# A second home for turned sums, a spread of output tiles 11 to 13, products of zeros in an early stage, and block-wise waits in a Trainium2 attention kernel

**Trace summary.** How to read it: one execution, slowest core, us unless ns; L and a number is a source line. 1 busy time by engine, 2 the same in 40 slices (tenths; PEclk the granted TensorE clock), 3 DMA queues, 4 the chain that set the end, 5 groups by cost and what they waited for, 6 DMA issues and landing times.

```text
span 493.1 us, 7575 instructions; the slowest of 8 cores (488.9 to 493.1 us)
## 1 busy us (share of the span) xinstructions
PE 459.5 (93%) x2362; PEld 221.4 (45%) x2362; DVE 211.8 (43%) x431; ACT 147.8 (30%) x326; POOL 100.3 (20%) x86
## 2 busy tenths in 40 slices
PE   5799999999989989999999999999999996993996
PEld 1235865555434434444444444444443442441442
DVE  5429978677774323213485913024132141130111
ACT  4444787555330021133233123222212221111001
POOL 0001221128962343400200202000002020002220
PEclk9999999999999999999999999999999997997899
DMA  7994799901108959530586598202116042026311
GB/s 194 335 319 194 225 311 264 252 20 21 24 2 188 279 109 242 163 85 2 155 208 186 107 200 149 54 1 34 38 39 143 1 118 70 1 43 149 100 51 43
DMA packets 68838, 63.11 MB, mean 128 GB/s; under 512 B 57376, under 2 KB 57504, under 8 KB 68032
## 3 DMA queue, kind: packets, MB, share of 16 engines
q1 hardware_dynamic: 63904, 44.22, 35.6%
q0 software_dynamic: 4896, 18.42, 12.8%
HBM read 42.76 MB, written 8.39 MB: 104 GB/s over the span
## 4 chain that ended last, share of the span: by engine, by line
PE 71%; DMA 7%; SPq 7%; POOL 7%; issue 3%; DVE 2%; ACT 1%; DVEq 0%; POOLq 0%; ACTq 0%
PE bank L507 19%; PE bank L470 18%; PE bank L539 11%; PE bank L457 11%; PE bank L531 9%; DMA xnT<-wqk 4%; SPq L825 4%; DMA pxt<-pxn 3%; POOL xn L878 3%; SPq L780 2%; POOL xn L875 2%; POOL xn L881 2%; PE bank L372 2%; PE bank L429 1%; DVE weff L772 1%
## 5 line engine op out<-in xcount | busy, mean ns | idle before, releaser
L470 PE MATMUL bank<-xnT,qT 128*128 128x512 bf16 (+1 forms) x528 | 116.8, 369 | 0.7 <-ACT qT L587 0.4
L686 DVE TENSOR_REDUCE negm<-bank 128x1 f32<-128x512 f32 (+1 forms) x72 | 47.4, 660 | 127.9 <-PE bank L470 110.7
L507 PE MATMUL bank<-xn,xs 128*128 128x512 bf16 x400 | 93.0, 383 | 0.0
L597 ACT ACTIVATE pr<-bank,negm 128x512 bf16<-128x512 f32 (+1 forms) x72 | 48.0, 666 | 146.0 <-DVE negm L686 145.7
L470 PEld LDWEIGHTS bank<-xnT,qT 128*128 128x128 bf16 x528 | 51.4, 98 | 58.4 <-issue 1.3
L531 PE MATMUL bank<-weff,xnT 128*128 128x512 bf16 x256 | 60.0, 379 | 1.2 <-DVE weff L772 1.2
L507 PEld LDWEIGHTS bank<-xn,xs 128*128 128x128 bf16 x400 | 39.6, 99 | 47.4 <-issue 2.2
L888 POOL DMA_DIRECT2D out<-xr x15 | 8.8, 584 | 245.6 <-DVE xr L736 240.1
L457 PE MATMUL bank<-xnT,m_sb 128*128 128x512 bf16 (+1 forms) x320 | 57.9, 336 | 0.2 <-issue 0.2
L736 DVE TENSOR_TENSOR xr<-bank,xr 128x512 f32<-128x512 f32 x32 | 22.0, 691 | 84.0 <-PE bank L539 68.8
L539 PE MATMUL bank<-wv_sb,pxt 128*128 128x512 bf16 x128 | 33.9, 419 | 15.0 <-DMA pxt<-pxn 14.0
(11 more groups left out here) (78 smaller groups left out, 361.6 us busy)
## 6 DMA issues: line engine op xcount, KB each, us to landing
xnT<-xall SPq DMA_DIRECT2D x18, 512.0 KB, 7.1
xr<-xown POOLq DMA_DIRECT2D x16, 512.0 KB, 4.8
out<-xr POOLq DMA_DIRECT2D x15, 512.0 KB, 4.0
xs<-xall SPq DMA_DIRECT2D x14, 512.0 KB, 6.3
xn<-wqk SPq DMA_DIRECT2D x8, 512.0 KB, 11.0
xnT<-wqk SPq DMA_DIRECT2D x8, 512.0 KB, 18.0
xn<-wker SPq DMA_DIRECT2D x4, 1024.0 KB, 14.9
wv_sb<-wvT POOLq DMA_DIRECT2D x2, 1024.0 KB, 17.2
```

Source lines behind the costliest of these rows:

```text
L470: mm = t.matmul(ps_s[n % 2][:, 0:w], q_of(p)[:, cc * 512 + (p % 4) * 128:cc * 512 + (p % 4 + 1) * 128], tokens_T[:, b, cc, 0:w], start=(cc ...
L507: mm = t.matmul(ps_px[h][:, :], prob[:, k * 128:(k + 1) * 128], xn[:, L * C + h * 512:L * C + (h + 1) * 512], start=(L == 0), stop=(last a ...
L597: s.activation(out=pr[n % 8][:, 0:w], in_=ps_s[n % 2][:, 0:w], func=AF.Exp, bias=negm[p % 2][:, b:b + 1], scale=1.0, accum_out=lsum[p % 2] ...
L686: v.reduce_max(negm[p % 2][:, b:b + 1], ps_s[n % 2][:, 0:w], axis=AX.X, negate=True).then_inc(v_mx, 1)
```

**Old kernel.**

| what | value |
| --- | --- |
| median of 3 runs | 495.14 us (494.8 to 495.26) |
| profiled execution | 494.64 us |
| its span, slowest core (core 1) | 493.1 us |
| spans of the 8 cores | 488.9 to 493.1 us |
| TensorE (PE) busy | 459.5 us (93%) |
| VectorE / ScalarE / GpSimd busy | 211.8 / 147.8 / 100.3 us |
| busy share of the 16 DMA engines, 10 to 40 us | 0.89 to 1.02 |
| last matmuls on TensorE | end at 489.8 us |
| mean granted clock of TensorE, core 1 | 0.983 |

**Task.**

```python
# x: [4, 4096, 1024] float32
xn = layernorm(x)
# attention, causal, one head of width 1024
q, k, v = xn @ Wq.T, xn @ Wk.T, xn @ Wv.T
attn = softmax(where(causal, q @ k.T / 32, -inf))
# ffn: kernel rounded to int4 steps, plus a rank-16 term
w = clip(round(kernel / s), -8, 7) * s        # s = max|kernel| / 7
x = x + attn @ v + xn @ w + bias + (xn @ a) @ b
```

**Modification.** Sums of odd tiles from 9 on are turned into the memory of the two buffers `ptb`, even ones into `pxt_last`; a "pd" of tile i waits for the last "w" of tile i-2. In the lists, "pd" of tiles 10 to 14 is issued earlier among the "td", "px" of tiles 12 and 13 comes ahead of the next tile's exponentials, and the "f" and "w" of tiles 9 to 13 are moved: those of 11 to 13 come as whole tiles at the boundaries between score tiles, and `f15.1` comes between `pt15` and `w15.0`. Four products of zeros follow each of the first three steps of "m". The first "f" waits for each of the 8 blocks of `weff` by itself. The list of VectorE, of which the hunk is left out below, moves its "w" and "mx" in the same manner.

```diff
@@ -93,14 +93,14 @@
 w2.1 f3.0 w3.0 f3.1 w3.1 x6.3 t7.0 t7.1 x7.0 f4.0 w4.0 f4.1 w4.1 f5.0 w5.0 f5.1 w5.1 t7.2 x7.1 t7.3
 x7.2 x7.3 f6.0 w6.0 f6.1 w6.1 q24 q25 q26 q27 q28 q29 q30 q31 f7.0 s8.0 s8.1 w7.0 s8.2 s8.3 f7.1
 s8.4 s9.0 s9.1 w7.1 f8.0 s9.2 x8.0 s9.3 x8.1 s9.4 x8.2 x8.3 x8.4 s10.0 s10.1 f8.1 s10.2 x9.0 s10.3
-x9.1 s10.4 x9.2 x9.3 s10.5 x9.4 w8.0 w8.1 s11.0 s11.1 f9.0 f9.1 x10.0 x10.1 s11.2 s11.3 x10.2 s11.4
-x10.3 s11.5 x10.4 x10.5 w9.0 w9.1 q32 q33 q34 q35 q36 q37 q38 q39 f10.0 s12.0 s12.1 x11.0 s12.2
-s12.3 x11.1 s12.4 x11.2 x11.3 s12.5 x11.4 s12.6 x11.5 w10.0 s13.0 s13.1 x12.0 s13.2 s13.3 x12.1
-s13.4 x12.2 x12.3 s13.5 x12.4 s13.6 x12.5 x12.6 f10.1 w10.1 s14.0 s14.1 f11.0 s14.2 w11.0 x13.0
-s14.3 x13.1 s14.4 x13.2 x13.3 s14.5 x13.4 s14.6 s14.7 x13.5 x13.6 f11.1 w11.1 s15.0 s15.1 f12.0
-s15.2 w12.0 x14.0 s15.3 x14.1 s15.4 x14.2 x14.3 s15.5 x14.4 s15.6 s15.7 x14.5 x14.6 x14.7 f12.1
-w12.1 f13.0 f13.1 w13.0 w13.1 f14.0 f14.1 x15.0 x15.1 w14.0 w14.1 x15.2 x15.3 x15.4 x15.5 x15.6
-x15.7 f15.0 pt15 w15.0 f15.1 w15.1
+x9.1 s10.4 x9.2 x9.3 s10.5 x9.4 w8.0 w8.1 s11.0 s11.1 f9.0 x10.0 x10.1 x10.2 s11.2 s11.3 x10.3 s11.4
+s11.5 x10.4 x10.5 w9.0 f9.1 w9.1 q32 q33 q34 q35 q36 q37 q38 q39 x11.0 s12.0 s12.1 x11.1 s12.2 s12.3
+x11.2 s12.4 x11.3 s12.5 x11.4 s12.6 x11.5 s13.0 s13.1 f10.0 w10.0 s13.2 x12.0 s13.3 x12.1 s13.4
+x12.2 x12.3 s13.5 x12.4 s13.6 x12.5 x12.6 f10.1 w10.1 f11.0 w11.0 f11.1 w11.1 s14.0 s14.1 x13.0
+s14.2 s14.3 x13.1 s14.4 x13.2 x13.3 s14.5 x13.4 s14.6 s14.7 x13.5 x13.6 f12.0 w12.0 f12.1 w12.1
+s15.0 s15.1 x14.0 s15.2 s15.3 x14.1 s15.4 x14.2 x14.3 s15.5 x14.4 s15.6 s15.7 x14.5 x14.6 x14.7
+f13.0 w13.0 f13.1 w13.1 f14.0 f14.1 x15.0 x15.1 w14.0 w14.1 x15.2 x15.3 x15.4 x15.5 x15.6 x15.7
+f15.0 pt15 f15.1 w15.0 w15.1
 """
 
 SCALAR_ORDER = """
@@ -113,8 +113,8 @@
 ln11 q27 q28 q29 q30 q31 e8.0 e8.1 e8.2 e8.3 e8.4 al8 e9.0 e9.1 e9.2 e9.3 e9.4 ln12 al9 px8 e10.0
 e10.1 ln13 e10.2 e10.3 e10.4 ln14 e10.5 px9 al10 ln15 e11.0 e11.1 e11.2 e11.3 e11.4 e11.5 al11 px10
 q32 q33 q34 q35 q36 q37 q38 q39 e12.0 e12.1 e12.2 e12.3 e12.4 e12.5 e12.6 al12 px11 e13.0 e13.1
-e13.2 e13.3 e13.4 e13.5 e13.6 al13 e14.0 e14.1 px12 e14.2 e14.3 e14.4 e14.5 e14.6 e14.7 al14 e15.0
-e15.1 px13 e15.2 e15.3 e15.4 e15.5 e15.6 e15.7 al15 px14 px15
+e13.2 e13.3 e13.4 e13.5 e13.6 al13 px12 e14.0 e14.1 e14.2 e14.3 e14.4 e14.5 e14.6 e14.7 al14 px13
+e15.0 e15.1 e15.2 e15.3 e15.4 e15.5 e15.6 e15.7 al15 px14 px15
 """
 
 VECTOR_ORDER = """
@@ -129,23 +129,23 @@
...
 SYNC_ORDER = """
 ld0 ld1 ld2 ld3 ld4 ld5 ld6 ld7 ld8 ld9 ld10 ld11 ld12 ld13 ld14 ld15 ld16 ld17 pd4 pd5 ld18 xd16
 ld19 xd17 ld20 xd18 ld21 xd19 pd6 xd20 ld22 xd21 ld23 pd7 xd22 xd23 td8.0 td8.1 td8.2 ld24 ld25
 td8.3 ld26 td8.4 ld27 td9.0 pd8 td9.1 td9.2 ld28 td9.3 td9.4 ld29 ld30 ld31 pd9 td10.0 td10.1 td10.2
-td10.3 td10.4 xd24 td10.5 xd25 xd26 xd27 xd28 xd29 xd30 xd31 td11.0 td11.1 td11.2 td11.3 pd10 td11.4
-td11.5 td12.0 td12.1 td12.2 td12.3 td12.4 td12.5 td12.6 td13.0 td13.1 td13.2 td13.3 td13.4 pd11
-td13.5 td13.6 td14.0 td14.1 td14.2 td14.3 td14.4 td14.5 td14.6 td14.7 pd12 td15.0 td15.1 td15.2
-td15.3 td15.4 td15.5 td15.6 td15.7 pd13 pd14
+td10.3 td10.4 xd24 td10.5 xd25 xd26 xd27 xd28 xd29 xd30 xd31 td11.0 td11.1 pd10 td11.2 td11.3 td11.4
+td11.5 td12.0 pd11 td12.1 td12.2 td12.3 td12.4 td12.5 td12.6 td13.0 td13.1 td13.2 td13.3 td13.4 pd12
+td13.5 td13.6 td14.0 td14.1 td14.2 td14.3 pd13 td14.4 td14.5 td14.6 td14.7 td15.0 td15.1 td15.2
+td15.3 td15.4 pd14 td15.5 td15.6 td15.7
 """
 
 def sums_to(f, by_dma):
@@ -193,7 +193,8 @@
     biasb = sb("biasb_s", [128, C], F32)
     pr = [sb(f"pr{i}", [128, 512], BF16) for i in range(8)]
     qT = sb("qT", [128, NCH * 512], BF16)
-    ptb = [sb(f"ptb{i}", [128, 512], BF16) for i in range(2)]
+    ptb_both = sb("ptb", [128, C], BF16)
+    ptb = [ptb_both[:, i * 512:(i + 1) * 512] for i in range(2)]
     pxn = sb("pxn", [128, C], BF16)
     pxt_last = sb("pxt", [128, C], BF16)
     diag = [sb(f"diag{i}", [128, 128], BF16) for i in range(8)]
@@ -279,7 +280,10 @@
         return chunks(wq_sb if w == "q" else wk_sb)[:, 2 * i:2 * i + 2, half * 512:(half + 1) * 512]
 
     def pxt(f):
-        return pxt_early[:, f * C:(f + 1) * C] if f < 8 else pxt_last[:, :]
+        if f < 8:
+            return pxt_early[:, f * C:(f + 1) * C]
+
+        return ptb_both[:, :] if f % 2 else pxt_last[:, :]
 
 
     def sem(n):
@@ -403,6 +407,11 @@
                         mm = m_product(i, k, dd)
                         if dd == NCH - 1:
                             mm.then_inc(t_m, 1)
+                if i == 0 and j < 3:
+
+                    t.wait_ge(v_ab, NCH)
+                    for _ in range(4):
+                        t.matmul(bank[7][:, :], ptb[0][:, 0:128], ptb[0][:, :], start=True, stop=True)
             elif kind == "mz":
                 if i == 0:
                     for n in (14, 15):
@@ -524,10 +533,10 @@
                 mm.then_inc(t_gm, 1)
                 turn_free = (v_ga, 1)
             elif kind == "f":
-                if i == 0 and j == 0:
-                    t.wait_ge(v_q, NCH)
                 out_bank(j)
                 for cc in range(NCH):
+                    if i == 0 and j == 0:
+                        t.wait_ge(v_q, cc + 1)
                     t.matmul(ps_o[j][:, :], tile_T(2 * i)[:, cc, :],
                              chunks(weff[:, :])[:, cc, j * 512:(j + 1) * 512],
                              start=(cc == 0), stop=False)
@@ -726,8 +735,8 @@
                 v.reciprocal(out=rinv[i % 2][:, :], in_=ltot[:, :]).then_inc(v_rl, 1)
             elif kind == "pt":
                 v.wait_ge(t_pt, sums_to(i, False))
-                if i >= 9:
-                    v.wait_ge(t_w[1], i)
+                if i >= 10:
+                    v.wait_ge(t_w[1], i - 1)
                 v.tensor_copy(out=pxt(i), in_=ps_x[:, :]).then_inc(v_pt, 1)
             elif kind == "w":
                 v.wait_ge(t_w[j], i + 1)
@@ -812,8 +821,8 @@
                 y.wait_ge(a_px, i + 1)
                 if i == 4:
                     y.wait_ge(t_s, CH0[4])
-                if i >= 9:
-                    y.wait_ge(t_w[1], i)
+                if i >= 10:
+                    y.wait_ge(t_w[1], i - 1)
                 y.dma_start_transpose(out=chunks(pxt(i)), in_=pxn[:, :]).then_inc(d_pt, 16)
             elif kind == "td":
                 n, w = idx(i, j), width(i, j)
```

More of the change, by code:

```diff
@@ L131 @@
 w8.0 ap10.1 w8.1 ap10.2 nm29 ap10.3 nm30 ap10.4 nm31 ap10.5 lt10 mx11.0 mx11.1 mx11.2 mx11.3 mx11.4
-mx11.5 al11 ap11.0 lt11 ap11.1 ap11.2 w9.0 ap11.3 ap11.4 w9.1 ap11.5 mx12.0 mx12.1 mx12.2 mx12.3
-mx12.4 mx12.5 mx12.6 al12 ap12.0 lt12 ap12.1 w10.0 ap12.2 ap12.3 mx13.0 ap12.4 ap12.5 mx13.1 ap12.6
+mx11.5 al11 ap11.0 lt11 ap11.1 ap11.2 w9.0 ap11.3 ap11.4 ap11.5 w9.1 mx12.0 mx12.1 mx12.2 mx12.3
+mx12.4 mx12.5 mx12.6 al12 ap12.0 lt12 ap12.1 mx13.0 ap12.2 ap12.3 mx13.1 ap12.4 ap12.5 ap12.6 w10.0
 mx13.2 mx13.3 mx13.4 mx13.5 mx13.6 al13 ap13.0 lt13 ap13.1 ap13.2 ap13.3 ap13.4 ap13.5 w10.1 ap13.6
[L135 to L138, removed]
+w11.0 w11.1 mx14.0 mx14.1 mx14.2 mx14.3 mx14.4 mx14.5 mx14.6 mx14.7 al14 ap14.0 lt14 ap14.1 ap14.2
+ap14.3 ap14.4 ap14.5 ap14.6 ap14.7 w12.0 w12.1 mx15.0 mx15.1 mx15.2 mx15.3 mx15.4 mx15.5 mx15.6
+mx15.7 al15 ap15.0 lt15 ap15.1 ap15.2 ap15.3 ap15.4 ap15.5 ap15.6 ap15.7 w13.0 w13.1 w14.0 w14.1
+pt15 w15.0 w15.1
 """
```

**After the run.** Faster: a run takes 4.4% less time than it did.

The changed kernel takes 474.06 us (median of 4 runs, 473.27 to 474.57) against 495.2 us (4 runs). The ratio is 0.956, with a 95% interval of 0.953 to 0.960, so 4.4% of the time is gone. The profiled execution took 474.57 us.

A forecast was written before the change was run, and what follows sets the result against it. TensorE was taken to bound the kernel; 19.6 + 1.0 + 1.2 = 21.8 us off 495.1 us gives 473.3 us, and half a microsecond allowed makes 473.8 us, with 471.5 to 478.5 us holding it 8 times in 10.

The forecast's parts named there:

- The waits and the slow products: TensorE's three "w" waits for turned sums, 14.0 us, and slow products behind them, 5.6 us, all go: 19.6 us.
- the second price: Low clock after the "w" waits slows TensorE's next products, costing 1.7 + 1.3 + 2.6 = 5.6 us.
- The argument by which a sum would land in time: Second home and earlier "pd": sums land with six or more groups of eight products left, 1.9 us each.
- The end: At the last tile, f15.1 fills the 1.01 us in which w15.0 waited for VectorE's copy.
- The wait for weff: The first "f" starts on the blocks of `weff` that are ready, so its wait of 1.2 us goes.
- The products of zeros: They fall where TensorE waits for weights arriving by DMA; worth nothing either way.
- The allowance of half a microsecond: Half a microsecond added for small new waits and the two last stores, which come closer together.
- The strongest way to a slower kernel: "pd" waiting in SyncE's list holds up "td" behind it; three weighted sums wait, 32 us, about 505 us; slower 0.02.

**Why the prediction was right.**

The forecast was 473.8 us with a range of 471.5 to 478.5 us; measured were 474.06 us against 495.2 us before. By its large terms it holds in the median of the cores: the waits, the slow products and the end were put at 20.6 us, and the stretch from the last queries to the last matmul lost 187.43 - 166.88 = 20.55 us. That the total is within 0.3 us is in part luck. In the profiled executions the span of the slowest core fell by 20.1 us, not by the 21.3 us of the forecast, for the slowest core after lost 1.89 us in a middle stretch, which no term foresaw.

**The main cause.** SyncE issues its transposing transfers in the order of one list, and in the kernel before the turned sums of a tile stood in it behind transfers of a later tile's probabilities (those of tile 12 behind all eight of tile 14), which become ready late and cost 1.2 to 2.0 us of issue each. So three "w" steps of TensorE stood still for 14.0 us. With the new order of that list and the second home, and nothing else of the change, the transfer of tile 12's sums went out at 376.88 us instead of 407.60 us (slowest cores), all three waits were gone, the stretch from the last queries to the last matmul went from 187.43 to 168.05 us in the median of the cores, and the kernel took 476.26 us. With the second home alone all three waits stayed, at 1.78, 4.18 and 7.97 us.

**The waits and the slow products (19.6 us expected).** 14.0 us of waiting and 5.6 us of products at a low clock were to go together, on TensorE's own path. The run with the home and SyncE's list measured 187.43 - 168.05 = 19.4 us. The reading of the second price was right: it stood in no row of waits, only in the durations of the products behind them (3.57 us for eight instead of 1.89 us).

**The argument by which a sum would land in time.** The prediction gave it as the second home together with the earlier issue, and some distance on TensorE. The distance was said to be six or more groups of eight products. It was more, and without the moves on TensorE: with the home and SyncE's list alone, "f" and "w" at their old places, tile 12's transfer went out 32 us ahead of the "w" that reads it, and no "w" waited. That the new list needs a second home is read from the lists and was not run: with one home, tile 11's transfer in its new place would wait for a "w" that itself comes behind sums needing transfers further down the list. What the second home brings by itself is small where the list is already changed. With one home in the changed kernel, and "pd" of tile 11 moved back behind the "w" that frees it, only one "w" waited for its sums, for 1.60 us, and the kernel took 477.56 us.

**The end (1.0 us).** `f15.1` between the turning of the last sums and their use took away 1.01 us of waiting. All the other lists together with it are worth 168.05 - 166.88 = 1.17 us.

**The wait for weff (1.2 us).** It went on all 8 cores: from the first query to the first "f" it is 97.49 us instead of 98.75 us in the median. On two cores longer waits for ScalarE's exponentials (1.1 and 1.2 us in all, 0.3 us on the others) took nearly all of it back. On the slowest core of the profiled execution it brought no net gain: from there to the last queries that core took 158.09 us, 1.89 us above the 156.20 us that half of the cores take, with two waits of "f" for VectorE's additions, 1.6 us in all. One core of the kernel before has such a wait too (1.07 us). Over all kernels 5 of the 16 cores with the block-wise wait have one there, and 6 of the 32 without it, so that the block-wise wait causes it isn't shown.

**The products of zeros (nothing either way).** In the median of the cores nothing is seen of them, 45.59 us up to the first query with them and 45.67 us without, side by side. The reason given is perhaps only half of it. They do fill time in which TensorE waits for weights: with them the longest such wait was 1.8 us on any core. Without them it was 2.1 to 3.9 us on the 6 of 32 cores whose granted clock fell to 0.93 while M is made, and on none of the 16 cores with them did it fall so far. That was not foreseen; with so few cores it is a hint and not shown.

**The allowance of half a microsecond.** From the last matmul to the end the changed kernel takes 4.02 us instead of 3.30 us, 0.72 us more, where half a microsecond was allowed for this and for small waits. That the two last stores come closer together explains little of it: without the zeros and with one wait for weff, but with the same lists, it is 3.40 us. The rest lies in the landing of the last stores: SyncE waits 2.4 to 2.6 us for it on all 16 cores of the two kernels with zeros and block-wise waits, and 1.7 to 2.0 us on the 32 cores of those without. Which of the two parts does this, and how, stays open.

**The strongest way to a slower kernel** was that a "pd" standing ahead would hold up the "td" behind it. That did not happen: in the changed kernel TensorE waits for no transfer of sums or of probabilities behind the last queries, on any core, where all 8 take 166.88 us. The mechanism is real, though, where the second home is taken away again: the transfer of tile 9's sums then waits for its home, the probabilities of tile 10 behind it go out late, and their weighted sums wait 0.80 to 0.98 us on all 8 cores.

**What to carry to other kernels.**

An engine that issues transfers in order is a queue like any other: ask of each late transfer what stands ahead of it in the list, before buying it another buffer. A buffer is worth having where it lets the transfer be issued earlier, and little by itself. A transfer that waits for its buffer also holds up those behind it. When you price a long wait of TensorE, add the slow products behind it: 5.6 us on top of 14.0 us here.

**What the runs showed of the hardware.**

- Waits of 1.60 and 1.78 us left the next eight products at 1.89 us, at a granted clock of 1.00, which is 2.4 GHz. Behind waits of 4.18, 4.71 and 7.97 us eight products took 3.57 us; behind the first two the granted clock in them was 0.50, the lower level of 1.2 GHz, and the eight after those still took 2.90 us (behind 4.18 us) and 3.18 us (behind 4.71 us). The long waits are those of the slowest cores of the kernel before and of the one with the second home alone; on the other cores of these two the eight took 3.04 to 3.57 us behind waits of 4.06 to 4.96 us. The Trainium skill, "TensorE: Matmul & The Clock Gate", section "Why this matters for your kernels", says that a long idle gap of TensorE between bursts of matmuls takes the clock back to the lower level; these rows agree.
- While M is made, 25 us in which TensorE waits for weights up to four times, the mean granted clock from 15 to 40 us was 0.93 on 6 of the 32 cores of the four kernels without products of zeros (none of them in the kernel before), and 0.98 or more on the 16 cores of the two kernels with them. Whether this pays isn't shown: on the last core of each kernel the first product of queries came at 46.79 and 47.24 us with zeros, and at 46.85, 46.94, 46.96 and 49.66 us without. In the first 15 us, ahead of the zeros, the clock was 0.89 to 0.91 on some cores of either sort:

```profile
0.00:15.00 15.00, 8.99 (x26) 2.81 (x27) 8.81 (x15) 7.74 (x12) 0.90 (x5) 0.89 0.79 208
15.00:40.00 25.00, 24.54 (x114) 10.96 (x113) 10.66 (x19) 10.25 (x14) 0.00 (x0) 1.00 0.99 328
```

  These are windows of core 7 of the changed kernel; from 15 us on its clock is full.
- The transfer of a turned sum lands in a median of 3.2 and 3.3 us after the change and of 4.4 us before it. On the slowest core before, the three that TensorE waited for took 4.34, 5.00 and 5.24 us, right behind four to six "td". So a late place in the list can cost twice: the sum is issued late, and it lands later. How much of the second the list does by itself isn't shown, for with the second home and SyncE's list alone the medians are still 3.8 and 4.1 us.
